# Another axis order for the query and key parts that pass through DRAM

### What does this kernel compute?

```python
# first block: not causal; elu + 1 and rotary on q and k
q, k = _apply_rope(elu(q) + 1.0, sin, cos), _apply_rope(elu(k) + 1.0, sin, cos)
attn = softmax(einsum('bhnd,bhmd->bhnm', q, k) * scale)
attn_out = einsum('bhnm,bhmd->bhnd', attn, v)
# second block: causal, q, k and v from plain projections, again 16 heads of width 8
```

### What was edited?

The axes of the scratch go from (q or k, batch, term, group, pair, channel, j, token) to (q or k, batch, group, pair, term, channel, j, token). What one load reads becomes one contiguous stretch of 192 KB, in 48 rows of 4 KB. What one store writes, contiguous before, becomes one stretch of 32 KB for each group and pair: 2 stretches in portion 0, 6 in portion 1 and 8 in portion 2, from 32, 96 and 128 partitions with 2 KB each. The operands' rows are then ordered by term and channel instead of channel and term, for q and k alike. The number of DMAs, their bytes and the order of all instructions stay.

```diff
--- before.py
+++ after.py
@@ -409,7 +409,7 @@
         at = slice(first * GROUP * HEAD_DIM, last * GROUP * HEAD_DIM)
         for which in range(2):
             for c in self.BLOCKS[which][level]:
-                sp.dma_start(self.parts[which, b, c, first:last].rearrange("g p d j t -> (g p d j) t"),
+                sp.dma_start(self.parts[which, b, first:last, :, c].rearrange("g p d j t -> (g p) (d j) t"),
                              self.part[level][at, which, b * SEQ:(b + 1) * SEQ]).then_inc(self.stored[portion], 16)
 
     def load(self, sp, unit):
@@ -419,7 +419,7 @@
             for p in range(2):
                 at = TILE_ROWS * p
                 sp.dma_start(dst[at:at + TERMS * HEAD_DIM, :, :],
-                             self.parts[which, b, :, g, p].rearrange("c d j t -> d c (j t)")).then_inc(self.loaded[r], 16)
+                             self.parts[which, b, g, p].rearrange("c d j t -> (c d) j t")).then_inc(self.loaded[r], 16)
 
 
 def project_heads(nc, k, tag, h, A, rotary, operands):
@@ -2251,7 +2251,7 @@
         k.mod = sb("mod", [P, 2, 6, BATCH])
         k.psum = ctx.enter_context(nc.psum_tensor("psum", [P, 8, 512], F32))
 
-        k.parts = nc.dram_tensor("qk_parts", (2, BATCH, TERMS, GROUPS, 2, HEAD_DIM, 2, SEQ), BF16).ap()
+        k.parts = nc.dram_tensor("qk_parts", (2, BATCH, GROUPS, 2, TERMS, HEAD_DIM, 2, SEQ), BF16).ap()
         k.z = nc.dram_tensor("z_heads", (BATCH, HEADS, SEQ, HEAD_DIM), F32).ap()
         k.gate_rows = nc.dram_tensor("gate_rows", (2 * ROUNDS, EXPERTS, TOK // 2), F32).ap()
         prologue(nc, k, A)
```

### What did one profiled run look like?

How to read it: one execution, slowest core, us unless ns; L and a number is a source line. 1 busy time by engine, 2 the same in 40 slices (tenths; PEclk the granted TensorE clock), 3 DMA queues, 4 the chain that set the end, 5 groups by cost and what they waited for, 6 DMA issues and landing times. The chain is left out here.

```text
span 1805.8 us, 29185 instructions
## 1 busy us (share of the span) xinstructions
PE 1567.3 (87%) x11008; PEld 855.6 (47%) x11008; DVE 1385.4 (77%) x1948; ACT 1192.3 (66%) x2306; POOL 637.6 (35%) x516
## 2 busy tenths in 40 slices
PE   6589999997589887798986999999976699999998
PEld 4112222222356664566651233333324588788886
DVE  3899999993677546775437999999925399999996
ACT  2348888886367752677524677777772677877776
POOL 1930000000477551676204122222223255555554
PEclk9679999999689987899986899999996899999999
DMA  2320000000111100111003201111002011111111
GB/s 74 95 98 19 19 19 19 19 2 1 68 30 31 31 24 19 27 32 34 4 6 106 89 19 22 22 22 25 4 6 72 29 48 48 42 48 46 44 48 53
DMA packets 66875, 66.03 MB, mean 37 GB/s; under 512 B 39176, under 2 KB 42888, under 8 KB 66224
## 3 DMA queue, kind: packets, MB, share of 16 engines
q1 hardware_dynamic: 66096, 61.94, 11.9%
q10 hardware_dynamic: 576, 2.16, 0.3%
q0 software_dynamic: 64, 0.07, 0.0%
HBM read 40.85 MB, written 14.81 MB: 31 GB/s over the span
## 5 line engine op out<-in xcount | busy, mean ns | idle before, releaser
L878 ACT ACTIVATE att_probs<-psum 128x512 f32<-128x512 f32 x1024 | 535.2, 604 | 196.3 <-PE psum L806 195.7
L889 DVE TENSOR_REDUCE att_neg_max<-psum 128x1 f32<-128x1024 f32 x512 | 600.6, 1218 | 29.6 <-PE psum L777 23.8
L777 PE MATMUL psum<-att_k_op,att_q_op 48*128 48x512 bf16 x1024 | 350.4, 408 | 41.1 <-DMA att_k_op<-qk_parts 19.6
L806 PE MATMUL psum<-att_q_op,att_k_op 50*128 50x512 bf16 x1024 | 313.5, 387 | 19.6 <-ACT att_probs L878 19.6
L1973 ACT ACTIVATE moe_hidden<-psum,moe_b 128x512 f32<-128x512 f32 x256 | 167.4, 690 | 83.7 <-PE psum L76 83.5
L69 DVE TENSOR_TENSOR moe_hidden_low<-moe_hidden,moe_hidden_high 128x512 fp32r<-128x512 f32 x192 | 202.4, 1102 | 5.4 <-ACT moe_hidden_high L1979 5.3
L824 PE MATMUL psum<-att_probs,att_v 128*32 128x512 f32 (+2 forms) x1664 | 203.2, 558 | 2.9 <-ACT att_sums L870 2.8
L806 PEld LDWEIGHTS psum<-att_q_op,att_k_op 50*128 50x128 bf16 x1024 | 78.1, 94 | 251.1 <-ACT att_probs L878 187.7
L965 POOL TENSOR_TENSOR att_diag<-att_probs,att_triangle 128x512 f32<-128x512 f32 x64 | 82.0, 1280 | 272.7 <-PE psum L827 176.7
L2034 POOL TENSOR_TENSOR moe_hidden_low<-moe_hidden,moe_hidden_high 128x512 fp32r<-128x512 f32 x64 | 94.0, 1469 | 169.0 <-ACT moe_hidden_high L1979 168.9
L777 PEld LDWEIGHTS psum<-att_k_op,att_q_op 48*128 48x128 bf16 x1024 | 72.4, 95 | 165.5 <-DVE att_neg_max L889 120.4
(11 more groups left out here) (246 smaller groups left out, 2901.4 us busy)
## 6 DMA issues: line engine op xcount, KB each, us to landing
moe_spread_weights<-gate_rows SPq DMA_DIRECT2D x64, 256.0 KB, 3.2
wl_v_shift<-wl_v SPq DMA_DIRECT2D x62, 128.0 KB, 2.2
att_q_op<-qk_parts SPq DMA_DIRECT2D x32, 192.0 KB
att_k_op<-qk_parts SPq DMA_DIRECT2D x32, 192.0 KB
qk_parts<-att_hi SPq DMA_DIRECT2D x12, 256.0 KB, 4.2
qk_parts<-att_hi SPq DMA_DIRECT2D x12, 192.0 KB, 3.1
qk_parts<-att_mid SPq DMA_DIRECT2D x8, 256.0 KB, 4.3
moe_w<-in_moe_w SPq DMA_DIRECT2D x2, 1024.0 KB, 8.5
```

What stands on the lines that cost most here:

```text
L777: mm = pe.matmul(buf[:, half * CHUNK:(half + 1) * CHUNK], q_op[it % RING][at_rows(p, MAX_ROW), j, t * P:(t + 1) * P], k_op[it % RING][at_r ...
L806: pe.matmul(st_bank[e % 3], k_op[it % RING][at_rows(p, MAX_ROW + 2), j, t * P:(t + 1) * P], q_op[it % RING][at_rows(p, MAX_ROW + 2), j, ha ...
L878: act.activation(probs[:, g % PB, h, :], st_bank[e % 3], ACT.Exp, scale=scale).then_inc(exp_done, 1)
L889: dve.tensor_reduce(neg[:, t, p, j:j + 1], ring[e % 2], AX.X, ALU.max, negate=True).then_inc(ring_free, 1)
```

### How fast was the old version?

| What | Value |
| --- | --- |
| Time, median of 3 runs (lowest to highest) | 1807.94 us (1807.67 to 1809.68) |
| Time of the profiled execution | 1807.94 us |
| Span of the profiled execution | 1805.8 us |
| TensorE (PE) busy | 1567.3 us (87%) |
| VectorE (DVE) busy | 1385.4 us (77%) |
| ScalarE (ACT) busy | 1192.3 us (66%) |
| GpSimd (POOL) busy | 637.6 us (35%) |
| SyncE's and ScalarE's hardware DMA queue (q1) | 66096 packets, 61.94 MB, 11.9% of 16 engines' span |
| Granted TensorE clock, mean | 0.927 |

### What did the forecast say?

The prediction took each attention stage, where the change acts, as bound by a serial hand-off through DRAM. Stores +8 and +12 us, loads -4 us, sum +16 us: 1807.9 + 16 = 1824 us, range 1807 to 1835 us.

### What happened to the run time?

New time over old: 1.006, so slower.

| What | Before | After |
| --- | --- | --- |
| Time, median (lowest to highest) | 1807.86 us (1802.81 to 1812.83), 8 runs | 1819.12 us (1817.6 to 1824.21), 8 runs |
| Ratio after to before | | 1.006, 95% interval 1.0047 to 1.0075 |
| Profiled execution, time and span | 1807.94 us, 1805.8 us | 1818.17 us, 1816.0 us |
| Granted TensorE clock, mean | 0.927 | 0.924 |

The change costs 0.6%, which is 10.8 us of 1807.9 (8.5 to 13.6 us by the interval).

A forecast was written before the change was run, and what follows sets the result against it.

The forecast's parts named there:

- the outermost size sets the engines: DRAM transfers: the number of DMA engines follows the pattern's outermost size, 8 of 16 for old loads, 22.5 GB/s each.
- The stores' price: First group's twelve stores on 2 engines: 1 us until data start plus 18 us, delaying stages by 8 and 12 us.
- the load's gain: Between first load issue and first matmul, 7.3 us: 16 engines give back about 2 us in each attention stage.
- the other groups' stores hide: Other groups' stores, on 6 and 8 engines, take some 18 us; nearly all hide behind the lead of maxima.

### Why was the prediction right, and which of its terms were off?

The forecast was 1824 us (1807 to 1835), slower with a chance of 0.75. Measured were 1819.12 us, 0.6% above before (0.47% to 0.75%). It is in the range and on the side that was forecast.

**The main cause.** The first matmuls of each attention wait for a chain through DRAM: twelve stores, their landing, four loads. The change gave the first group's stores a DRAM pattern with 2 rows outermost, and they then ran on 2 of 16 DMA engines: the DMA share was 0.13 at 51 GB/s. First store to first load issue became 17.7 us in both attentions, against 10.9 and 6.8 us before. With only this pattern changed, in the old axis order (each stretch of 32 KB padded to 36 KB, so that the two stay apart) and with the old load, that time was the same 17.7 us and the kernel took 1828.4 us; 17.9 of the 21.7 us by which its profiled execution was longer than that of before lay between first store and first matmul. With the changed kernel's addresses and bytes, but a store for each head pair (16 rows outermost), it was 13.5 and 12.3 us, and the kernel took 1810.65 us. Both runs stood beside 1806.65 us of the kernel before.

**That the outermost size sets the engines** was read from one pair of rows before: loads with 8 outermost at a share of 0.50, stores with 96 at 0.97. It held: outermost sizes 2, 6 and 8 gave 0.13, 0.40 and 0.53. The Trainium skill says so in "DMA: Bandwidth & Descriptors", section "Why a DMA increments its semaphore by 16 and not by 1": the number of engines is the largest up to 16 that divides the slowest dimension of both patterns. All shares above agree.

**The stores' price** was put at 1 us until the data start and 18 us of data, at 19 to 22.5 GB/s for an engine (at 19 GB/s the 393 KB of an engine are 20.7 us, and the forecast wrote 20). Two engines moved 51 GB/s, 25.5 each, where they were busy throughout. The packets of the twelve stores ran for 16.1 us in each attention (24.4 GB/s for an engine), from 1.2 us after the first issue, and the load was issued 0.35 us after their end. So the term was 17.7 us instead of 19, and the delays were 6.7 and 10.9 us, where 8 and 12 were forecast. This and the load's gain are the terms that were mis-sized.

**The load's gain** was put at 2 us for each attention. It was 1.3 and 1.0 us. The forecast named the 16 engines and took the issues of the four loads, 2.75 us, as they stood. They fell to 1.7 us, and in the first attention the load's first packet ran 1.0 us after the first issue instead of 1.5. The packets then ran for 4.1 us on 16 engines, after 5.1 us on 8: a fifth less and not half, because the median packet of 4 KB took 0.29 us instead of 0.165. With the old load put back beside the new stores, issue to matmul was 7.3 us in the first attention and 6.7 us in the second, against 6.0 and 6.25 us with the new load.

**That the other groups' stores hide** held in the changed kernel: no wait of TensorE for them, or for what SyncE sends behind them, stands in its trace. It held only just. Behind the second batch's stores SyncE forwards the rows of maxima that the attention's later matmuls read. With the old load put back beside the new stores, TensorE waited 2.7 us for these rows, and 3.5 us with the split pattern in the old axis order.

**What stays open.** The hand-offs sum to 15.2 us on the path, close to the forecast of 16, but the ratio gives 10.8 us (8.5 to 13.6). The profiled executions differ by 10.2 us: 15.2 in the hand-offs, less 0.4 before the first store, 1.6 between the attentions' hand-offs and 3.0 behind the second. Between the first matmul of the first attention and the first store of the second the changed kernel took 879.4 us and the kernel before 881.0 us; from the first matmul of the second attention to the end it was 830.1 against 833.1 us. Over the other three kernels these stretches vary from 877.6 to 880.5 and from 831.1 to 835.3 us, while their instructions do the same work. So the profiles can't tell a return that belongs to the change from the spread of single executions, and no run isolated it.

### What carries over to other kernels?

Read the outermost size of both sides of a DMA pattern before the bytes: a layout that makes one side of a DRAM hand-off contiguous can leave the other side on 2 of 16 engines, and where a stage starts it waits for both sides. Fewer engines are cheap where the transfer is issued far ahead (in the changed kernel the later groups' stores, on 6 and 8 engines, held up no matmul), and cost all of their added time where the next stage waits for it (6.7 and 10.9 us here). The share of DMA engines in a window of the trace, times 16, tells the number as long as these engines always have work. Where the issues are the limit it is too low: stores on 16 engines, issued one in 0.45 us, showed 0.27.

### What did the runs show of the hardware that was not expected?

- Twice the engines carried these loads only about a quarter faster: 786 KB ran at 151 GB/s over 5.2 us on 8 engines and at 192 GB/s over 4.1 us on 16. A packet of 4 KB took 0.16 us (median) on 8 engines and 0.26 to 0.33 us on 16.
- The number of engines alone does not make a packet slow. The stores' packets of 2 KB took 0.084 us (median) on 2 engines from 32 partitions, 0.13 to 0.14 us on 16 engines from the same 32 partitions (before), and again 0.084 us on 16 engines from 128 partitions (before, second batch). The slow packets go with many engines on few partitions, as the loads do with 48; whether that is the cause was not tested.
- The two engines of the first stores moved 25.5 GB/s each. Sixteen engines with the old stores moved 305 GB/s, 19 each, from 79 to 80 us, and 378 GB/s, 24 each, from 116 to 118 us.
- The issue of the same 192 KB load on SyncE took 0.68 (query) and 0.64 us (key) with 8 rows outermost and 0.40 and 0.42 us with 48 contiguous rows (medians).
- Each DMA leaves one small packet for every engine that it uses: the page's count changed by exactly -256 from before to after, and by +720 from there with the first group's stores split in two (48 x 16 - 24 x 2). So the packet count of a page also tells how a transfer was spread.
